# Attention scores of a cross-attention and FFN kernel: one fp32 matmul in place of three fp32r matmuls on split operands

## The chip, the cores and the metric

The kernel runs on one core of a Trainium2 chip. The metric is device time in microseconds (us), the median of several executions. Times inside the kernel come from one profiled execution. PE is TensorE, DVE is VectorE, ACT is ScalarE, POOL is GpSimd and SP is the engine that issues most transfers.

## The reference

```python
def attention(queries, keys, values, ...):        # 16 heads of 16
    q = (queries @ Wq + bq) ; k = (keys @ Wk + bk) ; v = (values @ Wv + bv)
    scores = einsum('bhld,bhsd->bhls', q, k) * 16 ** -0.5
    out = einsum('bhls,bhsd->bhld', softmax(scores), v)
    return out @ Wo + bo
def ffn(x, w_gate, w_up, w_down):                 # fp4(): blockwise FP4 quantize and dequantize, blocks of 16
    h = silu(fp4(x) @ fp4(w_gate).T) * (fp4(x) @ fp4(w_up).T)
    return fp4(h) @ fp4(w_down).T
x = x + tanh(g_xattn) * attention(layernorm(x), ctx, ctx, ...)
x = x + tanh(g_ffn) * ffn(layernorm(x), ...)
```

x is (2, 1024, 256) in fp32, the context (2, 77, 256), the FFN's inner width 704.

## The kernel before

The 2048 rows of x are 16 tiles of 128 rows, numbered n; the two batches take turns, so tile n uses the keys of batch n % 2. Every tile goes through the same stages: layernorm, transpose and query projection (`q_proj`), scores, softmax, transposes of the probabilities (`probs_T`), `values`, `attention_out`, the second norm and the quantization of x, `gate_up` in three column parts, the quantization of the hidden row, `hidden_T` and `down`. Most buffers have two copies.

Nothing is scheduled at run time. Each engine has a hand-written list of calls, several hundred long, and semaphores tie the lists together: `after=(s, v)` in a call on PE says which count must be reached before its PSUM bank may be written, and the helpers wait for their inputs themselves. The stages of several tiles are interleaved in these lists. `warm=k` puts k matmuls on zeros ahead of a call.

The scores of one tile come from two calls, `scores(n, 0)` and `scores(n, 1)`, of eight heads each. The queries stand transposed, 8 heads x 16 = 128 partitions per call, and the keys are masked per head into 8 x 77 = 616 columns. A call treats partitions 0 to 63 (four heads, 308 columns, PSUM bank 0 of `psS`) and partitions 64 to 127 (four heads, bank 1) as two halves of the array. Queries and keys are each split into a high part in the reduced format fp32r and the remainder, `qh + ql` and `kh + kl`, and each half runs three fp32r matmuls: `qh*kh` (L2018), `ql*kh` (L2020), `qh*kl` (L2022). `psS` has no second copy: the next call waits until ACT has read the last one (semaphore `s_ex`). After a call DVE takes the maxima of its eight heads (`maxima`, L880) and ACT makes the exponentials (`exps`, L368).

What the split needs: ACT writes `qh` from PSUM with the bias (`q_rounded`, L385, semaphore `q_hi`), then DVE reads the same PSUM bank and writes `ql` (`q_rest`, L874, semaphore `q_lo`), two instructions per tile; the bank is free for the next user when `q_lo` is counted. Once, at the start, DVE rounds and subtracts the keys (`keys_rounded` L781, `keys_rest` L785) and masks `kh` of batch 0 (`keys` L792), ACT masks `kh` of batch 1 (L332, eight instructions), and POOL masks `kl` of both (`keys_lo` L1705).

The other matmuls that the prediction speaks of: `values` (L2051) multiplies in fp32 with 32 stationary columns, so that each matmul uses one quarter of the array's columns; the source has 16 such matmuls per tile and the trace shows 32 instructions. `down` (L2106) has six full-size fp32 matmuls of 256 columns per tile. `gate_up` (L2081, L2082, L2086) is in fp32r. Transposes are L1912.

Of the kernel before, what the change touches and what calls it, by code (L numbers as in the profile page):

```python
# [39 lines left out]
ROWS_V = 8  # L40

# [28 lines left out]
def build(nc, x, ctx, g_x, g_f, Wq, bq, Wk, bk, Wv, bv, Wo, bo, Wg, Wu, Wd, ident_c, kmask_c, vmask_c, out):  # L70
    with ExitStack() as st:
# [3 lines left out]
        def sem(name):  # L75
            return st.enter_context(nc.semaphore(name))
# [54 lines left out]
        qh = sb("qh", [P, 2, KC, P], F32R)  # L131
        ql = sb("ql", [P, 2, KC, P], F32R)
# [50 lines left out]
        (s_fill, s_const, s_rows, s_cT, s_cTs, s_kT, s_kTs, s_ksp, s_kl, s_v, s_vs, s_vr, s_vb, s_tg,  # L183
         s_gbo) = [sem(n) for n in ("s_fill", "s_const", "s_rows", "s_cT", "s_cTs", "s_kT", "s_kTs", "s_ksp",
                                    "s_kl", "s_v", "s_vs", "s_vr", "s_vb", "s_tg", "s_gbo")]
        s_kh = [sem(f"s_kh{b}") for b in range(B)]
# [4 lines left out]
        (q_st, q_mv, q_ve, q_rstd, q_xn, q_xg, q_xnT, q_xnTs, q_q, q_hi, q_lo) = [  # L191
            sem(n) for n in ("q_st", "q_mv", "q_ve", "q_rstd", "q_xn", "q_xg", "q_xnT", "q_xnTs", "q_q", "q_hi", "q_lo")]
# [115 lines left out]
        def _(act):  # L308
# [18 lines left out]
            def keys(b):  # L327

                act.wait_ge(s_ksp, 1)
                act.wait_ge(l_kmask, 16)  # L330
                for hd in range(HPC):
                    ins = act.activation(kh[:, b, :, hd * S:(hd + 1) * S], kTh[:, :, b * S:(b + 1) * S].bitcast(F32),  # L332
                                         ACT.Copy, scale=kmask[:, hd:hd + 1])
                ins.then_inc(s_kh[b], 1)

# [43 lines left out]
            def q_rounded(n, bank):  # L379
# [63 lines left out]
            gate_tanh()  # L443
            xn_out(0, 0)
            q_rounded(0, 0)
            xn_out(1, 1)
            keys(1)
            values_out(0, 1)
            values_out(1, 1)
            exps(0, 0)  # L450
            exps(0, 1)
            q_rounded(1, 0)
            weights_c(0)
# [3 lines left out]
            weights_c(1)  # L457
            xn_out(2, 1)
# [1994 lines left out]
```

## Time and profile before

| | |
|---|---|
| median of 3 runs | 262.44 us (261.51 to 263.35) |
| profiled execution | 261.17 us |
| its span, first to last instruction | 259.4 us |
| outside the span | 1.8 us |
| busy PE / DVE / ACT / POOL | 94% / 89% / 71% / 56% |
| granted TensorE clock | 1.00 of full speed |

Busy shares are of the span. A matmul's busy time includes its way through the array, in which the next one already runs, so that PE counts as busy in short gaps too. The start-to-start distance of matmuls in a row is what one of them occupies.

### The profile page before, as it was taken

The page shows a single profiled execution, that of the slowest core. Times are in us where ns is not written, and L with a number is a line of the kernel's source. Part 1 is how long each engine was busy: PE and PEld are TensorE (multiplying, and loading weights), DVE is VectorE, ACT ScalarE, POOL GpSimd, SP SyncE. Part 2 cuts the span into 40 slices and gives each one's busy share as a digit, 9 for nine tenths or more (in the row PEclk, how much of TensorE's full clock was granted, in tenths as well). Part 3 has the DMA queues.
Part 4 walks back from the last instruction along what each step waited for, and adds up shares of the span by engine and source line. Part 5 has one row for each costly group of instructions (what it writes and reads, how often), then busy time and mean ns, then how long its engine had stood idle before and what let it go on. Part 6 is the DMA issues. An engine that isn't in the chain of part 4 may idle for free.

```text
span 259.4 us, 6137 instructions
## 1 busy us (share of the span) xinstructions
PE 244.8 (94%) x1881; PEld 194.0 (75%) x1881; DVE 230.6 (89%) x637; ACT 183.6 (71%) x790; POOL 144.2 (56%) x178
## 2 busy tenths in 40 slices
PE   7998989899998799998999999999999899999995
PEld 2665767567786678877888888888888687888884
DVE  2797998999999999999998988887998999989793
ACT  1179899899888799967998788579848653344431
POOL 0395956725226974587195719273755476436640
PEclk9999999999999999999999999999999999999999
DMA  5995000000000000000000000000000000000011
GB/s 116 327 374 162 1 3 0 3 1 4 1 3 1 0 3 3 3 6 16 20 3 3 5 18 20 4 21 1 18 4 24 0 24 0 20 23 20 20 42 43
DMA packets 9063, 8.82 MB, mean 34 GB/s; under 512 B 1580, under 2 KB 8519, under 8 KB 9031
## 3 DMA queue, kind: packets, MB, share of 16 engines
q1 hardware_dynamic: 7255, 7.63, 9.1%
q10 hardware_dynamic: 1776, 0.79, 1.2%
q8 instruction: 16, 0.26, 0.4%
q14 instruction: 16, 0.13, 0.2%
HBM read 6.33 MB, written 2.10 MB: 32 GB/s over the span
## 4 chain that ended last, share of the span: by engine, by line
PE 53%; DVE 28%; issue 6%; ACT 6%; POOL 4%; DMA 2%; SPq 0%; DVEq 0%; POOLq 0%; ACTq 0%
PE psO L2106 11%; PE psT L1912 9%; PE psG L2081 5%; PE psG L2086 4%; ACT probs L368 4%; PE psG L2082 4%; PE psO L1999 3%; PE psO L2051 3%; PE psO L2063 3%; DVE negmax L880 3%; PE psS L2018 3%; DMA wk<-in_L_xattn_Wk 2%; DVE ha L1015 2%; DVE tg L977 1%; DVE hm L993 1%
## 5 line engine op out<-in xcount | busy, mean ns | idle before, releaser
L368 ACT ACTIVATE probs<-psS,negmax 128x77 f32<-128x77 f32 x256 | 79.6, 340 | 9.0 <-DVE negmax L880 8.9
L368 ACT ACTIVATION_READ_ACCUMULATOR probs<-psS,negmax 128x1 f32 x256 | 56.9, 222 | 0.0
L2106 PE MATMUL psO<-wdT,hT 128*128 128x256 f32 x180 | 43.1, 381 | 0.1
L2081 PE MATMUL psG<-wgh,xqh 128*128 128x512 f32 (+1 forms) x96 | 41.1, 429 | 0.2
L1753 POOL TENSOR_TENSOR ha<-hc,ha 128x704 f32<-128x704 bf16 x15 | 23.5, 1568 | 27.7 <-DVE ha L1015 27.7
L2082 PE MATMUL psG<-wgl,xqh 128*128 128x512 f32 (+1 forms) x96 | 36.0, 375 | 0.0
L2106 PEld LDWEIGHTS psO<-wdT,hT 128*128 128x128 f32 x180 | 32.6, 190 | 4.3 <-issue 0.4
L394 ACT ACTIVATE pT<-psT 128x512 f32<-128x512 f32 (+1 forms) x48 | 26.3, 550 | 3.4 <-PE psT L1912 3.4
L880 DVE TENSOR_REDUCE negmax<-psS 128x8 f32<-128x616 f32 x32 | 25.3, 790 | 3.6 <-PE psS L2022 3.5
L2086 PE MATMUL psG<-wgh,xql 128*128 128x512 f32 (+1 forms) x96 | 28.4, 376 | 0.0
L441 ACT ACTIVATE th<-psG 128x256 f32<-128x256 f32 (+1 forms) x48 | 18.3, 381 | 12.8 <-PE psG L2086 12.6
L1912 PE MATMUL psT<-ident,probs 128*128 128x128 f32 x160 | 25.5, 277 | 0.9 <-ACT pT L394 0.4
L423 ACT ACTIVATE hT<-psT 128x256 f32<-128x256 f32 (+1 forms) x30 | 14.7, 499 | 15.9 <-PE psT L1912 15.8
L1681 POOL TENSOR_TENSOR ve<-mv,eps 128x1 f32<-128x1 f32 x32 | 8.0, 251 | 30.4 <-DVE mv L861 17.3
L1688 POOL TENSOR_TENSOR rstd<-ve,mhalf 128x1 f32<-128x1 f32 x32 | 22.4, 699 | 4.3 <-POOL ve L1681 0.2
L1748 POOL TENSOR_TENSOR ha<-h,hr 128x704 f32<-128x704 f32 x15 | 22.1, 1471 | 1.5
L1912 PEld LDWEIGHTS psT<-ident,probs 128*128 128x128 f32 x160 | 18.6, 141 | 5.4 <-issue 1.9
L1759 POOL TENSOR_TENSOR hq<-ha,hs 128x704 f32<-128x704 f32 x15 | 20.9, 1394 | 1.2
L2081 PEld LDWEIGHTS psG<-wgh,xqh 128*128 128x128 f32 x96 | 18.1, 188 | 3.9 <-DVE h L986 1.5
L977 DVE SCALAR_TENSOR_TENSOR tg<-th,psG 128x256 f32<-128x256 f32 (+1 forms) x48 | 18.5, 386 | 2.4 <-ACT th L441 2.2
L2063 PE MATMUL psO<-wo,attT 128*128 128x256 f32 x64 | 17.0, 388 | 3.6 <-DVE attT L896 3.6
L2086 PEld LDWEIGHTS psG<-wgh,xql 128*128 128x128 f32 x96 | 17.7, 188 | 3.2 <-DVE xql L969 0.4
(130 smaller groups left out, 599.6 us busy)
## 6 DMA issues: line engine op xcount, KB each, us to landing
out_x<-X SPq DMA_DIRECT2D x16, 128.0 KB, 1.7
X<-in_x SPq DMA_DIRECT2D x2, 512.0 KB, 10.0
wraw<-in_L_ffn_w_down SPq DMA_DIRECT2D x1, 704.0 KB, 10.2
wraw<-in_L_ffn_w_gate ACTq DMA_DIRECT2D x1, 640.0 KB, 8.9
wraw<-in_L_ffn_w_up SPq DMA_DIRECT2D x1, 640.0 KB, 8.6
vblk<-in_vmask SPq DMA_DIRECT2D x2, 320.0 KB, 8.0
X<-in_x SPq DMA_DIRECT2D x4, 128.0 KB, 6.1
X<-in_x SPq DMA_DIRECT2D x2, 256.0 KB, 9.9
```

The lines of the kernel that those rows point to most:

```text
L368: ins = act.activation(probs[:, p, column(hd):column(hd) + S], psS[:, g % 2, k * S:(k + 1) * S], ACT.Exp, bias=negmax[:, p, hd:hd + 1], ac ...
L394: act.activation(pT[:, n % 2, a * P:(a + m) * P], psT[bank][:, 0:m * P], ACT.Copy).then_inc(b_pTs, 1)
L880: dve.tensor_reduce(negmax[:, n % 2, 2 * k * GH:2 * (k + 1) * GH].rearrange("p (r h) -> p r h", r=2), psS[:, :, 0:GW].rearrange("p r (h s) ...
L1688: pool.tensor_tensor(out_[:, p:p + 1], ve[:, p:p + 1], mhalf[:, :], ALU.pow).then_inc(s_out, 1)
L1748: pool.tensor_tensor(blocks(ha[:, p]), blocks(h[:, p]), per_block(hr[:, p], HB), ALU.mult).then_inc(d_a, 1)
L1753: pool.tensor_tensor(ha[:, p], hc[:, p], ha[:, p], ALU.subtract).then_inc(d_r, 1)
L1912: ins = pe.transpose(o[:, k * P:(k + 1) * P], src[:, k * P:(k + 1) * P], ident[:, :])
L2063: ins = pe.matmul(psO[bank][:, 0:D], attT[:, n % 2, k * P:(k + 1) * P], wo[:, k, :], start=(k == 0), stop=(k == KC - 1))
L2081: pe.matmul(o, xqh[:, p, k], wgh[:, k, at:at + w], start=(k == 0), stop=False)
L2082: pe.matmul(o, xqh[:, p, k], wgl[:, k, at:at + w], start=False, stop=False)
L2086: ins = pe.matmul(o, xql[:, p, k], wgh[:, k, at:at + w], start=False, stop=(k == KC - 1))
L2106: ins = pe.matmul(psO[bank][:, 0:D], hT[:, n % 2, c * P:(c + 1) * P], wdT[:, c, :], start=(c == DOWN[0]), stop=(c == DOWN[-1]))
```

## The change

Queries and keys are no longer split. `q` and `km` are plain fp32 tensors; each half of a call is one fp32 matmul instead of three fp32r ones. The halves of 64 partitions and the two PSUM banks stay. `q_rest`, `keys_rounded`, `keys_rest`, ACT's `keys(1)` and POOL's `keys_lo` are gone; DVE masks `km` of batch 0 and POOL `km` of batch 1. PSUM banks of `q_proj` are free at `q_hi`. Apart from these, every engine has the same calls as before in another order (PE 304 calls before and after; matmuls on zeros 55 before, 52 after).

```diff
-        kTh = sb("kTh", [P, KC, B * S], F32R)
-        kTl = sb("kTl", [P, KC, B * S])
-        kh = sb("kh", [P, B, KC, HPC * S], F32R)
-        kl = sb("kl", [P, B, KC, HPC * S], F32R)
+        km = sb("km", [P, B, KC, HPC * S])
...
-        qh = sb("qh", [P, 2, KC, P], F32R)
-        ql = sb("ql", [P, 2, KC, P], F32R)
+        q = sb("q", [P, 2, KC, P])
...
-                    act.activation(qh[:, n % 2, k], psO[bank][:, k * P:(k + 1) * P], ACT.Identity,
+                    act.activation(q[:, n % 2, k], psO[bank][:, k * P:(k + 1) * P], ACT.Identity,
...
-            def q_rest(n, bank):
-                p = n % 2
-                done(dve, q_hi, KC, n)
-                for k in range(KC):
-                    dve.scalar_tensor_tensor(out=ql[:, p, k], in0=psO[bank][:, k * P:(k + 1) * P],
-                                             scalar=bqc[:, k:k + 1], in1=qh[:, p, k].bitcast(F32), op0=ALU.add,
-                                             op1=ALU.subtract).then_inc(q_lo, 1)
...
-            def keys_lo(b):
-
-                pool.wait_ge(s_ksp, 2)
+            def keys(b):
+
+                pool.wait_ge(s_kTs, KC)
...
                 done(pe, q_hi, KC, n, k + 1)
-                done(pe, q_lo, KC, n, k + 1)
-                halves = [(psS[:, r, 0:GW], slice(r * P // 2, (r + 1) * P // 2), slice(r * GW, (r + 1) * GW)) for r in range(2)]
-                for o, rs, cs in halves:
-                    pe.matmul(o, qh[rs, p, k], kh[rs, p, k, cs], start=True, stop=False)
-                for o, rs, cs in halves:
-                    pe.matmul(o, ql[rs, p, k], kh[rs, p, k, cs], start=False, stop=False)
-                for o, rs, cs in halves:
-                    pe.matmul(o, qh[rs, p, k], kl[rs, p, k, cs], start=False, stop=True).then_inc(s_sc, 1)
+                for r in range(ROW_TILES):
+                    rs, cs = slice(r * ROWS, (r + 1) * ROWS), slice(r * GW, (r + 1) * GW)
+                    pe.matmul(psS[:, r, 0:GW], q[rs, p, k], km[rs, p, k, cs], start=True, stop=True).then_inc(s_sc, 1)
...
             q_proj(0, 0, warm=2)
-            xn_T(1, 1, after=(s_kTs, 2), warm=2)
-            values_in(1, warm=2)
-            scores(0, 0)
-            q_proj(1, 0, after=(q_lo, 2))
+            scores(0, 0, warm=3)
+            xn_T(1, 1, after=(s_kTs, 2))
+            values_in(1)
+            q_proj(1, 0, after=(q_hi, 2))
```

The order moved everywhere. Three places follow; in these rows an instruction's name is output<-stationary and moving operand as the program has them, then its shape and how many stand in a row.

On PE at the start, from the first query projection (`psO<-xnT,wq`) on. Before:

```order
L1999 MATMUL psO<-xnT,wq 128x128 x4
L1907 MATMUL psT<-zero 128x512 x2
L1912 MATMUL psT<-ident,xn 128x128 x2
L1907 MATMUL psO<-zero 128x512 x2
L1946 MATMUL psO<-wv,ctxT 77x256 x2
...
L2018 MATMUL psS<-kh,qh 128x308 x2
L2020 MATMUL psS<-kh,ql 128x308 x2
L2022 MATMUL psS<-kl,qh 128x308 x2
```

After:

```order
L1952 MATMUL psO<-xnT,wq 128x128 x4
L1860 MATMUL psS<-zero 128x512 x3
L1969 MATMUL psS<-km,q 128x308 x2
L1865 MATMUL psT<-ident,xn 128x128 x2
L1899 MATMUL psO<-wv,ctxT 77x256 x2
```

The first scores stand ahead of the second tile's transpose and of the values' projection instead of behind them.

On DVE at the same place, from the masking of the keys on (`wm`, `ws` and `wr` are the first piece of weight quantization, `negmax` the maxima of the first scores). Before:

```order
L792 TENSOR_TENSOR kh<-kTh,kmask 128x616 x2
L785 TENSOR_TENSOR kTl<-kT,kTh 128x308
L867 TENSOR_SCALAR xn<-X,mv,rstd 128x256
L814 TENSOR_REDUCE wm<-wraw 128x64
L819 TENSOR_SCALAR ws<-wm 128x64
L821 RECIPROCAL wm<-ws 128x64
L825 TENSOR_SCALAR wr<-wm 128x64
L874 SCALAR_TENSOR_TENSOR ql<-psO,bqc,qh 128x128 x2
```

After:

```order
L772 TENSOR_TENSOR km<-kT,kmask 128x616 x2
L847 TENSOR_SCALAR xn<-X,mv,rstd 128x256
L852 TENSOR_REDUCE negmax<-psS 128x8
L794 TENSOR_REDUCE wm<-wraw 128x64
L799 TENSOR_SCALAR ws<-wm 128x64
L801 RECIPROCAL wm<-ws 128x64
L805 TENSOR_SCALAR wr<-wm 128x64
```

The first weight piece now stands behind the first maxima, which wait for PE and ACT.

On PE at `scores(15, 0)`, with `gate_up` ahead of it. Before:

```order
L2081 MATMUL psG<-wgh,xqh 128x512
L2082 MATMUL psG<-wgl,xqh 128x512
L2086 MATMUL psG<-wgh,xql 128x512 x2
L2018 MATMUL psS<-kh,qh 128x308 x2
L2020 MATMUL psS<-kh,ql 128x308 x2
L2022 MATMUL psS<-kl,qh 128x308 x2
L2051 MATMUL psO<-pT,vblk 32x128 x16
```

After:

```order
L2028 MATMUL psG<-wgh,xqh 128x512
L2029 MATMUL psG<-wgl,xqh 128x512
L2033 MATMUL psG<-wgh,xql 128x512 x2
L1969 MATMUL psS<-km,q 128x308 x2
L2053 MATMUL psO<-wdT,hT 128x256 x6
```

Six instructions of a call have become two; what follows it is `down` and no longer `values`.

## Rows read from the trace of the kernel before

**Rows 1.** Page, busy time, share of span and instructions per engine.

```profile
PE 244.8 (94%) x1881; PEld 194.0 (75%) x1881; DVE 230.6 (89%) x637; ACT 183.6 (71%) x790; POOL 144.2 (56%) x178
```

**Rows 2.** Windows: stretch, length, busy us of PE, PEld, DVE, ACT, POOL.

```profile
18.00:118.00 100.00, 93.08 (x817) 72.76 (x816) 94.56 (x262) 88.38 (x417) 59.81 (x77) 1.00 0.06 19
118.00:200.00 82.00, 81.26 (x650) 67.32 (x649) 74.08 (x216) 64.80 (x291) 48.00 (x59) 1.00 0.04 11
200.00:259.00 59.00, 54.51 (x341) 45.22 (x339) 50.57 (x133) 24.46 (x69) 28.66 (x27) 1.00 0.06 21
```

**Rows 3.** Page, the chain that ended last, shares of the span.

```profile
PE 53%; DVE 28%; issue 6%; ACT 6%; POOL 4%; DMA 2%; SPq 0%; DVEq 0%; POOLq 0%; ACTq 0%
```

**Rows 4.** PE groups by line and shape: count, busy us, mean ns, idle before.

```profile
L2106 PE MATMUL psO<-wdT,hT 128*128 128x256 f32 x180 | 43.1, 381 | 0.1
...
L2051 PE MATMUL psO<-pT,vblk 128*32 128x128 f32 x512 | 17.9, 277 | 0.0
...
L2018 PE MATMUL psS<-kh,qh 64*128 64x308 f32 x64 | 13.1, 405 | 0.8 <-ACT probs L368 0.5
```

**Rows 5.** PE in order of time at 184 to 192 us: start, length, count.

```profile
184.46 1.89 PE L2106 MATMUL psO<-wdT,hT 128*128 128x256 f32 x8
...
189.40 0.63 PE L2086 MATMUL psG<-wgh,xql 128*128 128x512 f32 x2
189.96 0.41 PE L2018 MATMUL psS<-kh,qh 64*128 64x308 f32 x2
190.21 0.30 PE L2020 MATMUL psS<-kh,ql 64*128 64x308 f32 x2
190.35 0.30 PE L2022 MATMUL psS<-kl,qh 64*128 64x308 f32 x2
190.58 1.12 PE L2051 MATMUL psO<-pT,vblk 128*32 128x128 f32 x32
191.63 1.56 PE L2106 MATMUL psO<-wdT,hT 128*128 128x256 f32 x6
```

**Rows 6.** DVE groups by line: count, busy us, mean ns, idle before.

```profile
L874 DVE SCALAR_TENSOR_TENSOR ql<-psO,bqc,qh 128x128 fp32r<-128x128 f32 x32 | 9.3, 331 | 1.1 <-ACT qh L385 1.1
...
L785 DVE TENSOR_TENSOR kTl<-kT,kTh 128x308 f32<-128x308 f32 x1 | 0.5, 470 | 0.0
...
L781 DVE CAST kTh<-kT 128x308 fp32r<-128x308 f32 x1 | 0.3, 288 | 0.0
```

**Rows 7.** Windows of line L874 alone (the queries' remainders).

```profile
18.00:118.00 100.00, 5.29 (x18) 1.00 0.06 19
118.00:200.00 82.00, 3.41 (x12) 1.00 0.04 11
```

**Rows 8.** Windows of line L2022 alone (two instructions per call of scores).

```profile
18.00:118.00 100.00, 5.44 (x36) 3.37 (x36) 1.00 0.06 19
118.00:200.00 82.00, 3.63 (x24) 2.24 (x24) 1.00 0.04 11
200.00:259.00 59.00, 0.30 (x2) 0.19 (x2) 1.00 0.06 21
```

**Rows 9.** All engines in order of time, 10 to 18 us.

```profile
10.22 1.50 DVE L792 TENSOR_TENSOR kh<-kTh,kmask 128x616 fp32r<-128x616 f32 x2
...
12.19 4.86 POOL L1705 TENSOR_TENSOR kl<-kTl,kmask 128x616 fp32r<-128x616 f32 x4 [1.48 <-DVE kTl L785]
...
12.35 1.21 DVE L814 TENSOR_REDUCE wm<-wraw 128x64 f32<-128x1024 f32 x1
...
12.66 0.62 ACT L385 ACTIVATE qh<-psO,bqc 128x128 fp32r<-128x128 f32 x2 [1.38 <-PE psO L1999]
...
16.62 0.41 PE L2018 MATMUL psS<-kh,qh 64*128 64x308 f32 x2
...
18.21 0.33 ACT L368 ACTIVATE probs<-psS,negmax 128x77 f32<-128x77 f32 x1 [0.84 <-DVE negmax L880]
```

More of the change, by code:

```diff
@@ L2177, in _ @@
[L2177 to L2187 removed]
+            values_rows(0, 0, 0, after_v=(q_hi, 4))
@@ new lines, in _ @@
+            scores(1, 0, warm=2)
+            xn_T(2, 1, after=(q_xnTs, 2))
+            values_rows(1, 1, 1, after_v=(s_vs, 2))
+            scores(1, 1, warm=3)
+            q_proj(2, 0, after=(s_vb, 1))
+            sums_T(0, 0, after=(b_pTs, 1))
+            probs_T(0, 1, 1, after=(q_xnTs, 3))
+            scores(2, 0, warm=10)
+            probs_T(0, 2, 1, after=(b_pTs, 2))
+            probs_T(1, 0, 0, after=(b_rcTs, 1))
+            weights_T(0, 0, after=(s_vb, 1), warm=2)
+            values(0, 1, after=(s_vb, 2))
@@ new lines, in _ @@
+            scores(9, 0)
+            probs_T(8, 1, 0, after=(b_pTs, 25))
+            q_proj(10, 0, after=(b_at, 8))
+            attention_out(7, 1, after=(b_x1, 7))
+            probs_T(8, 2, 0, after=(b_pTs, 26))
+            gate_up(4, 0, 1, after=(w_ds, 3))
+            scores(9, 1)
+            hidden_T(1, 0, 1, after=(c_lo, 5))
+            gate_up(4, 1, 0, after=(c_h, 12))
+            down(0, 0, 1, after=(b_x1, 8))
+            sums_T(8, 0, after=(b_pTs, 27))
+            down(0, 1, 1)
@@ new lines, in _ @@
+            gate_up(4, 2, 1, after=(c_h, 13))
+            scores(10, 0)
+            values(8, 0, after=(q_hi, 22))
+            xn_T(11, 1, after=(d_hTs, 3))
+            hidden_T(1, 1, 0, after=(b_rcTs, 9))
+            down(1, 0, 1, after=(d_out, 1))
+            x_T(5, 0, after=(d_hTs, 4))
+            attention_out(8, 0, after=(b_at, 9))
+            probs_T(9, 0, 1, after=(q_xnTs, 12))
+            probs_T(9, 1, 0, after=(c_lo, 6))
+            gate_up(5, 0, 0, after=(c_h, 14))
+            scores(10, 1)
@@ new lines, in _ @@
+            down(1, 1, 1)
+            hidden_T(2, 0, 1, after=(b_pTs, 28))
+            gate_up(5, 1, 1, after=(c_h, 15))
+            hidden_T(2, 1, 0, after=(b_pTs, 29))
+            xn_T(12, 1, after=(d_hTs, 5))
+            q_proj(11, 0, after=(b_x1, 9))
+            x_T(6, 0, after=(d_hTs, 6))
+            gate_up(5, 2, 0, after=(c_h, 16))
+            probs_T(9, 2, 1, after=(q_xnTs, 13))
+            gate_up(6, 0, 1, after=(c_h, 17))
+            scores(11, 0)
+            values(9, 1, after=(d_out, 2))
@@ new lines, in _ @@
+            down(2, 0, 0, after=(q_hi, 24))
+            hidden_T(3, 0, 0, after=(c_lo, 7))
+            sums_T(9, 1, after=(b_pTs, 30))
+            down(2, 1, 0)
+            probs_T(10, 0, 0, after=(d_hTs, 7))
+            probs_T(10, 1, 1, after=(b_rcTs, 10))
+            scores(11, 1)
+            sums_T(10, 0, after=(b_pTs, 31))
+            q_proj(12, 0, after=(d_out, 3))
+            x_T(7, 1, after=(b_pTs, 32))
+            xn_T(13, 0, after=(b_rcTs, 11))
+            gate_up(6, 1, 0, after=(c_h, 18))
@@ new lines, in _ @@
+            xn_T(15, 1, after=(b_pTs, 40))
+            sums_T(12, 0, after=(d_hTs, 12))
+            scores(14, 0)
+            values(12, 1, after=(b_x1, 12))
+            probs_T(13, 1, 1, after=(q_xnTs, 16))
+            x_T(9, 0, after=(b_rcTs, 13))
+            attention_out(12, 0, after=(d_out, 5))
+            gate_up(9, 0, 0, after=(c_h, 26))
+            sums_T(13, 0, after=(c_lo, 10))
+            down(5, 0, 1, after=(b_at, 13))
+            q_proj(15, 0, after=(b_x1, 13))
+            probs_T(13, 2, 0, after=(b_rcTs, 14))
```

1947 lines of the change are left out of this document (924 added, 1023 removed).

## The prediction

> **What bounds the kernel now.** I read the page first: PE is busy 94% of the span and DVE 89% [rows 1], so neither is plainly the bound and a mean does not decide. The chain of waits has 53% PE and 28% DVE in it [rows 3]: the bound changes hands. The windows say where. From 18 to 118 us DVE is busy 94.6 of 100 us and PE 93.1, of which a part is matmuls on their way out of the array; from 118 to 200 us PE is busy 81.3 of 82 us while DVE has 7.9 us free; from 200 to 259 us the last tiles' FFN drains with both between 86% and 92% [rows 2]. So time taken from DVE counts up to 118 us, and time added to PE counts from 118 to 200 us. Ahead of 18 us a chain runs through all engines to the first exponentials, which start at 18.21 us [rows 9]. ACT is never the bound over a whole stretch; POOL is busy 56% of it [rows 1].
>
> **PE: a call of scores.** Around the call at 189.96 us the two halves of each pair start together (two instructions, 0.41 us long together, one of them 0.405), the pairs follow after 0.25 and 0.14 us, and the next work starts 0.23 us after the last pair [rows 4, 5]. I split these 0.62 us: three passes of 0.14 us, 0.11 us of weights loaded in the open ahead of the second pair, 0.09 us on the way out. What an fp32 pass costs is shown by `down`: eight instructions of 256 columns last 1.89 us together and 0.38 us each, so one follows the other after (1.89 - 0.38) / 7 = 0.216 us [rows 4, 5]; for 308 columns that is 0.216 x 308 / 256 = 0.26 us. And it counts twice: `down` has 15 x 6 = 90 matmuls in the source and 180 in the trace [rows 4]. A half of 64 partitions is thus two instructions of 0.26 us, four per call.
>
> What the trace does not show is whether two such halves in fp32 run beside each other, when the program issues both instructions of one half and then both of the other. The ends: side by side, 0.11 + 2 x 0.26 + 0.09 = 0.72 us, that is +0.10 us per call; one after the other, 0.11 + 4 x 0.26 + 0.09 = 1.24 us, +0.62 us; with only the middle two overlapping, three passes, 0.98 us, +0.36 us. Below these, two passes at the fp32r pace of 0.14 us would give -0.14 us, which the fp32 pace of `down` speaks against. The nearest row is `values`: fp32, one quarter of the columns per matmul, its two instructions also issued one behind the other and often two matmuls in a row on the same quarter. Its 32 instructions of 128 columns leave PE for the next work after 191.63 - 190.58 = 1.05 us [rows 5]; one after the other at 0.108 us each they would need 3.5 us, four at a time 0.86 us. So all four quarters are in use, whatever the order of issue. I take +0.10 us per call. There are 18 calls from 18 to 118 us, 12 from 118 to 200 us, one behind [rows 8] and one ahead of 18 us: 32 x 0.10 = 3.2 us of PE, 1.2 us of it in the stretch that PE bounds.
>
> The Trainium skill bears on just this point. Its page "TensorE: Matmul & The Clock Gate" (Part 3, packing small matmuls) says that matmuls start and end strictly in program order and only weight loads are pulled ahead; taken literally the second half could not start before the first half's second instruction, which is the three-pass case, +0.36 us a call. Its page "TensorEngine Tiling (Array Packing)" (Tiling Modes) says that tiles work independently, which is the two-pass case. The 1.05 us of `values` sides with the second.
>
> **DVE: what goes.** `q_rest` is 32 instructions in pairs; their busy time by stretch is 5.29 us up to 118 us and 3.41 us from 118 to 200 us [rows 7]; the one pair left lies ahead of 18 us, where the same two instructions take 0.6 us. At the start 0.47 us of `keys_rest` and 0.29 us of `keys_rounded` go too [rows 6]. In the DVE-bound stretch 5.3 us come off the path; PE must fit in behind, with 18 x 0.10 = 1.8 us more, and it has 6.9 us of idle there by [rows 2] and more than that in distances, so I charge nothing. In the PE-bound stretch the 3.4 us only add to DVE's 7.9 us of idle: nothing. Should PE's cover be less than that, each 0.10 us of a call counts in full there too, 1.8 us at most. The step from `q_proj` to the scores also gets 0.6 us shorter, but the queries of a tile are projected a tile or so ahead of its scores, so I count nothing for it.
>
> **Banks.** The PSUM bank of `q_proj` is free one DVE pair earlier, which can only help. I put it at nothing, since PE already works without a gap from 118 us on [rows 2].
>
> **The start.** Now the first scores start at 16.62 us, although `qh` is ready at 12.66 + 0.62 = 13.28 us: POOL masks `kl` from 12.19 to 17.05 us, DVE first takes the weight maxima at 12.35 us, and PE has other work in front [rows 9]. Afterwards the call stands right behind the projection and needs only `q` and `km`; DVE masks `km` for 1.5 us from about 10 us, so it is ready by 11.7 us. The first scores can start at about 13.4 us, 3.2 us sooner, and so can the exponentials. Against it, DVE now waits for these scores with the whole first weight piece queued behind the wait: it has nothing from about 12.4 to 14.2 us, 1.8 us, which eats what it sheds there (0.76 us of keys and 0.6 us of the first remainder). The weight pieces reach POOL 1 to 2 us later, and the first `gate_up` hangs on them, but that is far behind. So the gain is 3.2 us if attention bounds the next 40 us and about 0 if DVE does; DVE's share is the larger later on, ACT's at first. I take 2.0 us. ACT also loses eight maskings of keys at the start; these lie on the way to the same exponentials and are in the 3.2 us.
>
> **The new order.** It moves nothing from one engine to another besides the above. The third place in the orders, around `scores(15, 0)`, has the same kind of neighbours: `gate_up` ahead, full-size fp32 behind. I can't price several hundred positions by rows; I put them at 0 with 3 us to each side.
>
> **Sum**, against the profiled execution of 261.17 us: start -2.0, up to 118 us -5.3, from 118 to 200 us +1.2, behind it +0.1, order 0: -6.0 us, 255.2 us. The median of the runs lies 1.27 us above the profiled execution, so 262.44 - 6.0 = 256.4 us.
>
> **Rivals.**
> *Three passes.* The halves overlap only in the middle, +0.36 us a call: +4.3 us from 118 to 200 us, +0.4 us behind it; before 118 us 18 x 0.36 = 6.5 us fill PE's 6.9 us of idle, DVE's 5.3 us then come off only in part, say 3. With the start, -2.0 - 3.0 + 4.7 = -0.3 us: 262.1 us, within 1%. For it: the program issues both instructions of one half first. Against it: the 1.05 us of `values` [rows 5]. The Trainium skill's rule of strict program order, in "TensorE: Matmul & The Clock Gate", Part 3, is this rival.
> *Four passes, slower.* The halves don't overlap at all, +0.62 us: +7.4 us from 118 to 200 us, +0.6 us behind it, 11.2 us before, of which 6.9 us are covered and the rest undoes DVE's gain to about -1: -2.0 - 1.0 + 8.0 = +5.0 us, 267.4 us. It decides from about +0.4 us per call on. For it: nothing but that no row shows fp32 in two row halves. Against it: fp32r pairs start together there.
> *The order takes nothing off.* DVE's free time is spread over waits that the new lists have in other places; PE-bound and DVE-bound stretches stay as long and only the start gains: 262.44 - 2.0 = 260.4 us.
> *The order gives more.* Work moves from the PE-bound stretch to the earlier one, so that the remainders count there too: another 3.4 us and the full 3.2 us at the start, 251.8 us or less.
>
> **How the numbers follow.** Forecast 54%, three passes 16%, four passes 7%, order takes nothing 11%, order gives more 12%. A measurement of this kernel can tell about 1%, 2.6 us, from no change, so faster means under 259.8 us and slower over 265.1 us. Faster: nearly all of the forecast (0.51), all of the last rival, a fifth of the two near zero: 0.68. Slower: the four passes, a quarter of the three, a little of the order: 0.14. The rest, 0.18, is within 1%. Range: the forecast's own is 252 to 260 us; to leave out no more than 2 in 10 it must reach over the three passes and the lower rival, 250 to 265.5 us.
>
> **What would show it.** In the changed kernel's trace a call should have four matmul records on 64 rows, two pairs 0.26 us apart or all four close together, and 0.7 us to the next work; 1.0 or 1.2 us there means one of the slow rivals. The first exponentials should start at 15 us. DVE should be busy about 220 us, 10 us less, and PE's stretch without idle should begin sooner and be no shorter. Wrong would be the whole if PE had no idle left from 18 us on, or if the calls of scores up to 60 us followed each other no faster than now.

## The result, and the profile after

| | before | after |
|---|---|---|
| median | 262.04 us (261.51 to 263.35) | 266.42 us (265.26 to 267.62, 4 runs) |
| profiled execution | 261.17 us | 265.26 us |
| its span | 259.4 us | 263.4 us |
| mean granted clock of its TensorE | 1.00 | 0.994 |

The changed kernel is 1.4% slower: ratio 1.0135, 95% interval 1.0075 to 1.0194. The forecast was 256.4 us, and the result lies above the range as well. (The median of before is here that of four runs, one more than in the table ahead of the prediction.)

Executions of one kernel differ in their mean granted TensorE clock, and "at full clock" below means those with a mean of at least 0.9985. Before's median of those is 261.2 to 261.5 us in every series; none of the four executions of the changed kernel is one. The clock does not explain all of the spread: in the last series before's twelve executions at full clock took from 260.85 to 264.14 us, so that differences of some tenths between medians of few executions are not told apart from chance.

The page of the changed kernel (busy us, share, instructions; then the granted clock in 40 slices) beside [rows 1]:

```profile
PE 248.3 (94%) x1809; PEld 190.7 (72%) x1814; DVE 226.5 (86%) x603; ACT 181.0 (69%) x782; POOL 138.2 (52%) x176
...
PEclk9999799999999999999999999999999999999999
```

DVE is 4.1 us less busy than before, not 10, and PE 3.5 us more. In windows of the changed kernel (length, then busy us of PE, PEld, DVE, ACT, POOL, the clock, DMA), which answer to [rows 2]:

```profile
18.00:118.00 100.00, 92.32 (x763) 68.72 (x766) 90.87 (x237) 86.45 (x406) 56.45 (x77) 0.98 0.07 21
118.00:200.00 82.00, 82.00 (x627) 66.06 (x625) 71.44 (x204) 62.89 (x279) 41.22 (x51) 1.00 0.03 11
```

DVE fell from 94.6 to 90.9 us in the first stretch, and the kernel got no shorter for it: DVE waits instead. What it waits for, in the changed kernel (us in total, times, longest), over the whole span and then from 18 to 118 us:

```profile
DVE negmax L852 <- PE psS L1969: 10.6, 15, 1.5
...
DVE negmax L852 <- PE psS L1969: 7.3, 10, 1.5
```

and in the kernel before, likewise:

```profile
DVE negmax L880 <- PE psS L2022: 3.5, 9, 0.8
...
DVE negmax L880 <- PE psS L2022: 2.8, 7, 0.8
```

From 18 to 118 us DVE is busy 3.7 us less and waits 4.5 us more for the scores; over the whole span this wait grew by 7.1 us.

The call of scores is as forecast. PE in order of time around one call of the changed kernel, which answers to [rows 5] (start, length, count):

```profile
187.10 0.79 PE L1969 MATMUL psS<-km,q 64*128 64x308 f32 x4
187.82 1.12 PE L1998 MATMUL psO<-pT,vblk 128*32 128x128 f32 x32
```

Four records, 0.79 us long together, and 0.72 us to the next work. The call at 28.7 us takes 0.93 us, while the clock is low. Their group, which answers to the rows of L2018 to L2022 in [rows 4]:

```profile
L1969 PE MATMUL psS<-km,q 64*128 64x308 f32 x128 | 25.5, 474 | 1.2 <-ACT probs L357 1.1
```

The start is as forecast too, up to its first step ([rows 9] before). All engines of the changed kernel in order of time, 12 to 15.3 us:

```profile
12.02 2.45 POOL L1659 TENSOR_TENSOR km<-kT,kmask 128x616 f32<-128x616 f32 x2
12.08 1.30 DVE L847 TENSOR_SCALAR xn<-X,mv,rstd 128x256 f32<-128x256 f32 x1 [0.45 <-POOL rstd L1642]
...
13.56 0.79 PE L1969 MATMUL psS<-km,q 64*128 64x308 f32 x4
...
15.22 0.33 ACT L357 ACTIVATE probs<-psS,negmax 128x77 f32<-128x77 f32 x1
```

But the lead doesn't last. Start of each call of scores, in us, from the timelines of the two kernels:

| call | (0,0) | (0,1) | (1,0) | (1,1) | (2,0) | (3,0) | (4,0) | (5,0) | (15,1) |
|---|---|---|---|---|---|---|---|---|---|
| before | 16.6 | 20.8 | 25.7 | 30.0 | 34.4 | 44.5 | 54.7 | 63.7 | 202.1 |
| after | 13.6 | 18.8 | 23.6 | 28.7 | 35.5 | 45.3 | 55.1 | 65.4 | 201.7 |

A lead of 3.0 us at the first call is a lag of 1.1 us at the fifth. The last column can't be read as a lead: the new order leaves more work behind the last scores, 14 `gate_up` and 15 `hidden_T` where the old one leaves 12 and 14. From the last call to the end of the span it is 57.3 us in before and 61.8 us in the changed kernel; it is 57.2 to 57.4 us in every kernel of the old order below, and 61.8 to 61.9 us in every one of the new. The chain of waits of the changed kernel in that stretch shows what a round is made of (start, length, what):

```profile
29.76 0.81 DVE negmax L852
...
30.59 0.76 ACT probs L357 x5
...
31.41 1.75 ACT probs L357 x11
...
33.65 1.89 PE psS L1860 x8
35.54 0.77 PE psS L1969 x4
```

From one call of scores the chain goes to the maxima, to 16 exponentials, back to PE, and on to the next call. In this round eight matmuls on zeros (L1860) stand in it too: they are the `warm=10` of `scores(2, 0)`, which write the scores' bank and so must wait for the exponentials. And the clock fell. Windows of the changed kernel:

```profile
24.00:27.00 3.00, 2.96 (x26) 2.48 (x22) 2.51 (x4) 2.14 (x12) 2.10 (x2) 1.00 0.09 30
27.00:30.00 3.00, 2.06 (x9) 0.90 (x10) 1.49 (x6) 2.10 (x8) 1.58 (x4) 0.86 0.00 0
30.00:33.00 3.00, 2.83 (x14) 2.57 (x13) 2.69 (x6) 2.41 (x16) 0.68 (x2) 0.57 0.00 0
```

The granted clock is 0.57 between 30 and 33 us, near the 1.2 GHz level, and a query projection of eight matmuls that takes 1.16 us at 11.8 us takes 2.08 us there.

Why the forecast's largest term is missing can be read in the kernel before. Its chain of waits from 18 to 118 us has `q_rest` (L874) in it three times only:

```profile
41.05 0.60 DVE ql L874 x2
...
96.42 0.49 DVE ql L874 x2
...
105.63 0.60 DVE ql L874 x2
```

That is 1.7 us, where the prediction took all 5.3 us of it off the path.

### The profile page after: what moved, and what is told of

Same layout as the page of the kernel before. It is cut to its first block, busy times and chain, and to the rows that moved or that the text cites. A ratio compares the mean times of both kernels' runs of the same rounds, so it can differ in the third digit from the quotient of the medians.

```text
span 263.4 us, 5949 instructions
## 1 busy us (share of the span) xinstructions
PE 248.3 (94%) x1809; PEld 190.7 (72%) x1814; DVE 226.5 (86%) x603; ACT 181.0 (69%) x782; POOL 138.2 (52%) x176
## 4 chain that ended last, share of the span: by engine, by line
PE 53%; DVE 27%; ACT 8%; issue 6%; DMA 3%; POOL 1%; SPq 1%; DVEq 0%; POOLq 0%; ACTq 0%
PE psO L2053 10%; PE psT L1865 9%; ACT probs L357 8%; PE psS L1969 7%; PE psG L2028 4%; PE psG L2029 4%; PE psG L2033 4%; PE psO L2010 4%; DVE negmax L852 3%; DMA wq<-in_L_xattn_Wq 3%; PE psO L1952 3%; PE psO L1998 3%; PE psS L1860 2%; DVE hm L965 2%; DVE h L958 2%
## 5 line engine op out<-in xcount | busy, mean ns | idle before, releaser
L357 ACT ACTIVATION_READ_ACCUMULATOR probs<-psS,negmax 128x1 f32 x256 | 57.2, 224 | 0.0
L383 ACT ACTIVATE pT<-psT 128x512 f32<-128x512 f32 (+1 forms) x48 | 26.3, 559 | 5.8 <-PE psT L1865 5.8
L1969 PE MATMUL psS<-km,q 64*128 64x308 f32 x128 | 25.5, 474 | 1.2 <-ACT probs L357 1.1
L1635 POOL TENSOR_TENSOR ve<-mv,eps 128x1 f32<-128x1 f32 x32 | 7.1, 222 | 33.4 <-DVE mv L841 17.6
L1713 POOL TENSOR_TENSOR hq<-ha,hs 128x704 f32<-128x704 f32 x15 | 22.0, 1468 | 1.3 <-PE psT L1865 0.5
L1642 POOL TENSOR_TENSOR rstd<-ve,mhalf 128x1 f32<-128x1 f32 x32 | 19.8, 618 | 4.3
L1702 POOL TENSOR_TENSOR ha<-h,hr 128x704 f32<-128x704 f32 x15 | 21.0, 1401 | 1.3
```

The costliest lines, as they stand in the source:

```text
L357: ins = act.activation(probs[:, p, column(hd):column(hd) + S], psS[:, g % 2, k * S:(k + 1) * S], ACT.Exp, bias=negmax[:, p, hd:hd + 1], ac ...
L383: act.activation(pT[:, n % 2, a * P:(a + m) * P], psT[bank][:, 0:m * P], ACT.Copy).then_inc(b_pTs, 1)
L1702: pool.tensor_tensor(blocks(ha[:, p]), blocks(h[:, p]), per_block(hr[:, p], HB), ALU.mult).then_inc(d_a, 1)
L1713: pool.tensor_tensor(blocks(hq[:, p, 0:I]), blocks(ha[:, p]), per_block(hs[:, p], HB), ALU.mult).then_inc(d_q, 1)
L1969: pe.matmul(psS[:, r, 0:GW], q[rs, p, k], km[rs, p, k, cs], start=True, stop=True).then_inc(s_sc, 1)
```

## The experiments

Two theories stand against each other at first. **The round bounds**: up to 118 us no single engine is the limit but the loop of scores, maxima, exponentials, so DVE work outside it is worth 1.5 to 2.5 us at most, and PE's longer call counts in full. **The order is at fault**: the arithmetic gains as forecast and the new order loses it again. Every kernel was timed next to the kernel before; n is the number of runs.

**The arithmetic alone (e1).** The changed kernel's helpers in the kernel before's lists; `q_rest`, `keys_rounded`, `keys_rest` and ACT's `keys(1)` struck out. The lines show its edit against the changed kernel.

```diff
-            scores(0, 0, warm=3)
-            xn_T(1, 1, after=(s_kTs, 2))
-            values_in(1)
+            xn_T(1, 1, after=(s_kTs, 2), warm=2)
+            values_in(1, warm=2)
+            scores(0, 0)
...
```

> The new arithmetic (one fp32 matmul per half, no splitting) with every engine's list in the order of the kernel before; POOL masks the keys of batch 1 where it masked their remainders. Theory A, the new order costs and the arithmetic is worth what the prediction said: DVE busy about 10 us less than before, a call of scores 0.72 us, time 256 to 258 us, 0.975 to 0.985 of the kernel before. Rival B, the fp32 scores themselves cost (a later maximum in each round of scores, maxima and exponentials, or a lower clock): time 264 us or more, like the changed kernel.

Measured: 263.57 us (263.23 to 263.86, n 10), ratio 1.0043 [1.0007, 1.0078]; at full clock 263.49. So the arithmetic alone is 2 us slower, not 6 faster: the order is not the main cause. Its calls of scores are 1.2 us later than before's at the first (17.8), 1.0 at 118 us and 2.1 at the last (204.2). The first 1.2 us come from the start. DVE and POOL in order of time:

```profile
10.12 2.53 DVE L772 TENSOR_TENSOR km<-kT,kmask 128x616 f32<-128x616 f32 x2
12.56 1.31 DVE L847 TENSOR_SCALAR xn<-X,mv,rstd 128x256 f32<-128x256 f32 x1
...
16.30 1.91 DVE L873 TENSOR_SCALAR gbo<-bo_b,tg 128x256 f32<-128x256 f32 x1
```

```profile
10.59 3.14 POOL L1659 TENSOR_TENSOR km<-kT,kmask 128x616 f32<-128x616 f32 x2
16.13 1.93 POOL L1669 TENSOR_TENSOR wa<-wraw,wr 128x1024 f32<-128x1024 f32 x1 [2.40 <-DVE wr L805]
```

POOL now masks its half of the keys at once, where before it waited for `kTl` until 12.19 us [rows 9], and DVE's masking beside it takes 2.53 us in place of 1.50, the `xn` behind it 1.31 in place of 0.41 us.

**The clock (e2).** The changed kernel, and eight more zeros in the thin stretch.

```diff
+            fill(psG[1], 4)
             scores(1, 0, warm=2)
...
+            fill(psT[0], 4, after=(b_pTs, 1))
             scores(1, 1, warm=3)
```

> The changed kernel with two groups of four matmuls on zeros more, ahead of scores(1, 0) and scores(1, 1), where PE waits for the exponentials and where the granted clock falls to 0.5 soon after. Theory C, that fall of the clock costs: the clock stays at 1.00 from 28 to 33 us, the call of scores at 35.5 us comes 1.5 to 2 us sooner and the whole is 1.5 to 2 us faster than the changed kernel. Rival: the clock comes back and the time stays within 0.5 us, because DVE bounds what follows.

Measured: 264.7 us (264.3 to 265.45, n 10), ratio 1.0085 [1.0045, 1.0126], and the clock 1.000 in all ten. Between the medians that is 266.4 - 264.7 = 1.7 us for the fall of the clock, less what the eight added zeros cost. It is not the same in every execution: of the changed kernel's four, two with a mean clock of 0.993 and 0.994 took 265.3 and 265.5 us, and two with 0.981 and 0.974 took 267.4 and 267.6 us. In the profiled executions it can hardly be seen: spans of 263.4 and 263.3 us, and the call expected 1.5 to 2 us sooner came 0.7 us sooner (34.75), of which the first call already had 0.5.

**The new order with the old arithmetic (e3).** Before's helpers with `q_rest`, the split of the keys and three passes, called in the new lists' order.

```diff
             q_proj(0, 0, warm=2)
-            xn_T(1, 1, after=(s_kTs, 2), warm=2)
-            values_in(1, warm=2)
-            scores(0, 0)
+            scores(0, 0, warm=3)
+            xn_T(1, 1, after=(s_kTs, 2))
+            values_in(1)
...
```

> The old arithmetic (three fp32r matmuls on split operands, remainders on DVE, keys masked on ACT and POOL) with the lists of the changed kernel; each remainder of queries stands where DVE was in the changed kernel's trace when the queries came out of PSUM. Theory A: the new order costs about 8 us and the arithmetic saves about 5, so this is the slowest of all, 270 to 273 us. Rival B: the order is worth as much as the old one, 262 to 265 us.

Measured: 271.41 us (270.43 to 275.56, n 4), ratio 1.0322 [1.0211, 1.0433]. That lies in the range of Theory A. The profiled execution took 275.56 us, with the clock at 0.5 from 27 to 39 us, and says little. But an execution of e3 with a mean clock of 0.994 took 270.45 us, and one of the changed kernel with the same mean 265.26 us. So in the new order the new arithmetic is 5 us faster than the old, while in the old order (e1) it is 2 us slower. The price of the arithmetic depends on the order, and the new order has no gain of its own with either. Why the old arithmetic suits the new order so badly is not shown; `q_rest` was placed in these lists by hand.

**`q_rest` by itself (e4).** The kernel before without `q_rest`; the second pass multiplies `qh` again. It leaves out the product of the queries' remainder.

```diff
-            q_rest(0, 0)
...
-                    pe.matmul(o, ql[rs, p, k], kh[rs, p, k, cs], start=False, stop=False)
+                    pe.matmul(o, qh[rs, p, k], kh[rs, p, k, cs], start=False, stop=False)
```

> The kernel before without the queries' remainders on DVE (32 instructions, 9.3 us busy); the second of the three fp32r matmuls reads the high part again in place of the remainder, so the time on PE is the same and that part of the scores is left out. Theory of the prediction, DVE bounds up to 118 us: 5.3 us faster than the kernel before, ratio 0.98. Rival, a chain bounds that holds only 1.7 us of these instructions up to 118 us: 1.5 to 2.5 us faster, ratio 0.991 to 0.994.

Measured: 261.52 us (259.45 to 264.21, n 12) against 262.6 for the kernel before timed beside it, ratio 0.9951 [0.9902, 0.9999]; at full clock 259.68 against 261.3. All 32 instructions together are worth 1.6 us, about what the chain had of them; the theory of the DVE bound falls.

**The fp32 call by itself (e5).** The kernel of e1 with `q_rest` put back and waited for.

```diff
+            def q_rest(n, bank):
...
                 done(pe, q_hi, KC, n, k + 1)
+                done(pe, q_lo, KC, n, k + 1)
```

> fp32 scores in the old order as in the first experiment, but DVE still writes the queries' remainders, which nobody reads, and the scores and the banks still wait for them. The price of the fp32 calls and of the new masking of keys without any time taken from DVE: by the chain theory 1.5 to 2.5 us slower than the first experiment (265 to 266 us); by the DVE-bound theory 5 us slower than it (268.5 us).

Measured: 265.17 us (264.31 to 268.5, n 12), ratio 1.0105 [1.007, 1.014]; at full clock 265.18. Against e1 `q_rest` is worth 1.7 us, the second measurement of it. Its calls of scores are later than before's by 1.4 us at the first, 2.1 us at 59 and at 112 us, 4.0 us at the last. From 112 to 202 us that is 1.8 us over 13 calls, of which the 0.10 us per call are 1.3. Over the same 13 calls e1 loses 1.2 us, and e6, e7, e9, e10 and e16 below 1.2, 1.2, 1.0, 1.0 and 1.1: e5 is the exception.

**The start (e6, e7).** e6 is e1 with POOL's masking held back until two tiles of `xn` are done. e7 is e6 with the first scores, maxima and exponentials early, as in the new order.

```diff
                 pool.wait_ge(s_kTs, KC)
+                pool.wait_ge(q_xn, 2)
                 pool.wait_ge(l_kmask, 16)
```

```diff
+            scores(0, 0, warm=2)
             xn_T(1, 1, after=(s_kTs, 2), warm=2)
             values_in(1, warm=2)
-            scores(0, 0)
...
```

> The first experiment with one wait more: POOL masks the keys of batch 1 only after DVE has normalized tile 1, so that both engines do not mask at the same time. In the first experiment DVE's masking took 2.53 us there against 1.50 us before, and its next instruction 1.31 us in place of 0.41. Theory: these two cause the 1.2 us by which everything came later; the first scores start at 16.6 us again and the time is 262.2 to 262.6 us. Rival: DVE is late for another reason and the time stays 263.5 us.

> The last one with the first scores, their maxima and exponentials moved to the front as in the changed kernel, scores(0, 1) ahead of the first values_rows, and ACT's second query ahead of the values; the rest in the old order. If the rounds of scores, maxima and exponentials bound up to 60 us, as their distance of 4.3 us says, the calls up to 59 us come 2.5 to 3 us sooner and the time is 259.5 to 260.5 us. If the weights or DVE take it back, the calls come sooner only up to 40 us and the time stays near 262.4 us.

Measured: e6 263.19 us (262.44 to 265.39, n 12), ratio 1.0024 [0.9987, 1.0061]; e7 263.5 us (263.04 to 264.24, n 12), ratio 1.0033 [1.0001, 1.0064]. At full clock 263.23 and 263.4. In e6 the calls come 0.6 to 0.7 us sooner than in e1, and 0.3 us of that is left in the time; the 262.2 to 262.6 us of the theory didn't come. The masking on DVE takes 1.50 us again and the `xn` 0.41, but in this execution both started later, behind a transfer of `x`. In e7, which also puts the second call ahead of the values' rows, the first call stands at 12.7 us and the second at 18.7, but the third at 27.2 (e6: 26.3). PE in order of time, e7 and then e6:

```profile
23.96 3.04 PE L1861 MATMUL psT<-zero 128*128 128x512 bf16 x10 [0.22 <-issue]
26.84 0.38 PE L1866 MATMUL psT<-ident,xn 128*128 128x128 f32 x2
27.15 0.79 PE L1970 MATMUL psS<-km,q 64*128 64x308 f32 x4
```

```profile
22.93 2.32 PE L1861 MATMUL psT<-zero 128*128 128x512 bf16 x10
25.96 0.44 PE L1866 MATMUL psT<-ident,xn 128*128 128x128 f32 x2 [0.71 <-DVE xn L847]
26.33 0.79 PE L1970 MATMUL psS<-km,q 64*128 64x308 f32 x4
```

The third call stands in PE's list behind the transpose of tile 2. In e6 PE waits 0.7 us for that tile's layernorm ahead of it. In e7's profiled execution the clock was at 0.67 and 0.76 from 21 to 27 us, and the ten zeros take 0.7 us longer; but there too `xn` is ready at 25.67 us only, so that the call could have come at about 26 us at best. The 4.4 us by which the first call was early bought nothing: at full clock e7 is at 263.4 and e6 at 263.2 us. The start's term of the sum falls.

**Where the clock falls (e8, e9).** Three of the eleven zeros of `xn_T(2, 1)` moved ahead of `scores(0, 1)`, in the kernel before (e8) and in e6 (e9).

```diff
+            fill(psT[0], 3, after=(q_xnTs, 1))
             scores(0, 1)
...
-            xn_T(2, 1, after=(q_xnTs, 2), warm=11)
+            xn_T(2, 1, after=(q_xnTs, 2), warm=8)
```

> The kernel before with three of the eleven matmuls on zeros ahead of tile 2's transpose moved to before scores(0, 1), into PE's wait for the first exponentials. In the profile of the fourth experiment the clock fell to 0.5 right after that wait. If the fall comes from it, no execution shows a mean clock under 0.999 and the median falls from about 262.6 to 261.3 us. Rival, the fall has another cause: as many executions at 0.993 or lower as in the kernel before, and no gain.

> The same move of three matmuls on zeros in the sixth experiment (fp32 scores, old order, POOL's masking later): the best fp32 version so far. Expected 262.5 to 263.2 us, every execution at clock 1.000, still 1 to 2 us above the split version with the same move, which is the cost of 32 calls of 0.10 us more less what the remainders' 1.7 us on the chain give back.

Measured: e8 264.26 us (261.05 to 265.84, n 12), ratio 1.0009 [0.996, 1.0058]; e9 262.98 us (261.79 to 266.0, n 12), ratio 1.0005 [0.9962, 1.0048]. Moving zeros didn't keep the clock: it was full in 2 of 12 and 7 of 12 executions, so that the theory falls. In e8's profiled execution it fell from 27 to 36 us; in e4's it had fallen from 21 to 30 us. At full clock e9 is at 262.3 us, 1.0 under e6; e8's two are at 261.1, as before's. Windows of e8:

```profile
24.00:27.00 3.00, 1.54 (x8) 0.53 (x6) 2.22 (x6) 2.90 (x18) 2.31 (x3) 1.00 0.05 17
...
30.00:33.00 3.00, 3.00 (x16) 3.00 (x16) 2.43 (x6) 1.71 (x11) 3.00 (x3) 0.50 0.01 3
```

**Price of the fp32 call without POOL's part (e10).** e5 with POOL's masking held back.

```diff
                 pool.wait_ge(s_kTs, KC)
+                pool.wait_ge(q_xn, 2)
```

> The sixth experiment with the remainders kept on DVE (written, not read, but waited for): against the kernel before only the fp32 calls differ, and the place where the keys are masked. If every call counts in full: +3.2 us, 264.5 us at clock 1.000, where the kernel before takes 261.3 us. If only the 12 calls of the PE-bound stretch count: +1.2 us, 262.5 us.

Measured: 263.82 us (263.35 to 266.65, n 12), ratio 1.0062 [1.0021, 1.0103]; at full clock 263.5, that is 2.3 us over before, beside 3.9 us for e5. So the calls, with the masking of the keys on other engines, cost about 2.3 us of the 3.2 us that 32 x 0.10 makes. Against e6, `q_rest` is here worth 0.3 us at full clock and 0.6 by the medians, less than the 1.6 and 1.7 above.

The traces of the old order say the same by stretch. From the fifth call (34 us) to the nineteenth (112 us) e5 and e10, with `q_rest`, lose 0.3 us on before; e1, e6, e7 and e9, without it, gain 0.3. So in that stretch the fp32 calls cost 0.3 us of the 14 x 0.10, and `q_rest` is worth 0.7; beside the split calls (e4) it is worth 1.4 there.

**Added, not moved (e11), and POOL held back in the new order (e12).** e11 is the kernel before with eleven zeros more; the last four of them overwrite the product of values and rows of batch 1. e12 is e2 with the `wait_ge` of e6.

```diff
+            fill(psT[0], 3, after=(q_xnTs, 1))
             scores(0, 1)
...
+            fill(psG[1], 4)
             scores(1, 0)
...
+            fill(psG[1], 4)
             scores(1, 1)
```

> The kernel before with eleven multiplications of zeros added ahead of three calls of scores (three before (0, 1), four before (1, 0), four before (1, 1)), none taken away or moved. One theory: the kernel before loses 1 to 4 us in those executions in which its TensorE is seen at half speed somewhere between 20 and 36 us, because the stretch ahead was thin; more work in the thin stretch keeps the full clock in nearly all executions, and the median comes to 261 to 262 us against 262 to 263.4 for the kernel before (ratio 0.992 to 0.999). Rival: the added zeros stand in TensorE's strict order ahead of work that others wait for (11 x 0.22 us), the rounds start later, and the median is 263 us or more. Second rival: the clock falls at another place, as it did when three zeros were only moved, and nothing is won.

> The changed kernel in its own new order, with the eight zeros added ahead of scores(1, 0) and scores(1, 1), and GpSimd's masking of the second half of the keys held back until two tiles of xn are done, so that it doesn't run beside VectorE's first steps. With the zeros alone it took 264.7 us, 1.2 us above the fp32 arithmetic in the old order. If this surplus comes from the start, where VectorE's instructions are longer while GpSimd works (1.30 in place of 0.41 us), the time comes to 263.2 to 263.9 us. If it comes from the order behind it (14 in place of 12 calls of gate_up stand behind the last scores), it stays at 264.3 to 265 us and only the first calls are sooner.

Measured: e11 265.75 us (262.74 to 267.6, n 6), ratio 1.0138 [1.0074, 1.0201]; e12 264.7 us (264.16 to 266.22, n 12), ratio 1.0086 [1.0047, 1.0125]. At full clock e11 is at 265.15 us (3 of 6). In its profiled execution, the fastest (262.74 us), the zeros delay the call (1, 1) by 1.4 us (31.4 against 30.0), and every call from there to the last is 1.3 to 1.5 us late (203.5 against 202.1), and so is the span (260.8 against 259.4). A delay put into PE's list at 30 us is thus carried to the end undiminished, which is the expectation's first rival; in three of the six executions the clock fell as well, its second. e12 shows that POOL's masking is not what the new order costs; its expectation's other reading, the two `gate_up` more behind the last scores, is in keeping with it but wasn't tried by itself.

**The zeros behind the exponentials (e13 to e16).** The row that was left is PE of e2 in order of time (in brackets the idle time ahead and its cause):

```profile
32.72 2.10 PE L1860 MATMUL psS<-zero 128*128 128x512 bf16 x9 [2.01 <-ACT probs L357]
34.75 0.79 PE L1973 MATMUL psS<-km,q 64*128 64x308 f32 x4
```

PE waits 2.0 us for the exponentials and then runs 2.1 us of zeros ahead of `scores(2, 0)`. e13 puts them on a free bank, e14 leaves out four smaller ones as well, e15 (from before) and e16 (from e6) leave out the six that stand so in the old order.

```diff
+            fill(psG[0], 9)
-            scores(2, 0, warm=10)
+            scores(2, 0)
...
-            scores(3, 0, warm=3)
+            scores(3, 0)
...
-            scores(4, 0, warm=1)
+            scores(4, 0)
```

```diff
-            scores(2, 1, warm=4)
+            scores(2, 1)
...
-            scores(3, 1, warm=2)
+            scores(3, 1)
```

> The changed kernel in its new order with the eight added zeros (264.7 us), and one edit: nine of the ten zeros in scores(2, 0), which stood on the scores' bank and so behind the wait for the exponentials, now go ahead of the call to a bank that is free, where they run during that wait. Theory: the 2.1 us of zeros in the open were on the path; scores(2, 0) starts 1.9 us sooner (32.9 in place of 34.8 us), and the time comes to 262.8 to 263.5 us, which would be the whole of what the new order cost. Rival: something else is late next (VectorE's weight quantization or layernorm), the calls catch up within two rounds and the time stays at 264.3 to 265 us. Second rival: the clock falls, and the time is 266 us.

> As the run before, and the three zeros of scores(3, 0) and the one of scores(4, 0), which also stand behind a wait for the exponentials, are left out. Theory: another 0.6 to 0.9 us sooner at 45 us, 262.0 to 262.8 us. Rival: they were hidden, and nothing moves.

> The kernel before, with the four zeros of scores(2, 1) and the two of scores(3, 1) left out; they stand on the scores' bank behind the wait for the exponentials. In its trace they take 0.8 and 0.4 us ahead of the calls at 39.6 and 50.1 us. Theory (rounds bound the kernel up to 60 us, and TensorE's start times are carried on): about 1.2 us sooner at 50 us and 0.8 to 1.2 us at the end, 260.0 to 260.5 us in executions at full clock against 261.2. Rival: another wait takes their place, 261.0 to 261.5 us.

> The same six zeros left out in the fp32 arithmetic in the old order with GpSimd's masking held back (263.2 us). Theory: 262.0 to 262.5 us. Rival: 263.0 to 263.5 us.

| | median (n 12 each) | ratio | at full clock |
|---|---|---|---|
| e13 | 264.8 (263.36 to 266.15) | 1.0091 [1.0048, 1.0135] | 263.9 (6 of 12) |
| e14 | 264.2 (263.38 to 265.52) | 1.0054 [1.0017, 1.0092] | 264.1 (8 of 12) |
| e15 | 261.88 (259.19 to 264.36) | 0.9947 [0.9903, 0.9992] | 261.7 (7 of 12) |
| e16 | 261.51 (260.6 to 263.34) | 0.9944 [0.9904, 0.9985] | 261.0 (8 of 12) |
| before | 263.57 (260.85 to 266.16, n 35) | | 261.4 (12 of 35) |

e13 at full clock is 0.8 us under e2, half of what was expected. `scores(2, 0)` does start 1.4 us sooner (33.3), but at the next call 0.2 us of that are left (38.84 against 39.06), before the clock falls in this execution. PE of e13:

```profile
31.25 1.89 PE L1860 MATMUL psG<-zero 128*128 128x512 bf16 x8
33.32 0.79 PE L1973 MATMUL psS<-km,q 64*128 64x308 f32 x4 [0.19 <-ACT q L374]
...
38.84 0.79 PE L1973 MATMUL psS<-km,q 64*128 64x308 f32 x4 [1.64 <-ACT probs L357]
```

In e14 the theory failed: nothing came of the four smaller ones. In e16 six zeros less gave 2.2 us at full clock against e6 (263.2 to 261.0), more than both theories had; of the two profiled executions it is 0.5 us shorter only. By the medians it beats the kernel before, whose clock is lower in 23 of its 35 executions; at full clock the two are level within what can be told (261.0 against 261.4). e15 beats before by the medians too, but at full clock the theory's 260.0 to 260.5 didn't come (261.7, from 259.2 to 262.1). The fair comparison is e16 against e15, which leaves out the same zeros: 261.0 against 261.7 us at full clock, 261.5 against 261.9 by the medians. So the fp32 call can be had at no cost in time that these runs can tell, but not with the gain that was forecast.

## Why the prediction was wrong

The forecast's sum was -6.0 us. Measured is +4.4 us between the medians (266.42 against 262.04), and +5.1 us against before at full clock (261.3), to which the steps below refer:

| step | forecast | measured |
|---|---|---|
| fp32 calls | +1.3 us (18 of 32 charged at nothing) | +2.3 (e10) to +3.9 (e5), both with the keys' masking moved |
| `q_rest` off the path | -5.3 | -1.6 (e4), -1.7 (e1 against e5), -0.3 (e6 against e10) |
| start | -2.0 | 0 (e7), and in the new order the 3.0 us lead is gone by 35 us; in e1 the first call is 1.2 us later, which e5's price holds |
| order | 0 | +1.2 (e2 against e1), with eight zeros more |
| clock | not in the sum | +1.7 (after against e2), with eight zeros less |

3.9 - 1.7 + 1.2 + 1.7 = +5.1 us: these are the differences from before to e5, to e1, to e2 and to the changed kernel, so that they add up by themselves and the sum proves nothing. It is one way through the kernels; with e3 in it the arithmetic would be worth -5 us and the order more than +5.

**The step that failed most is "DVE: what goes".** It read DVE's 94.6 of 100 us [rows 2] as the bound of the stretch and took 5.3 us off. PE at 93.1 us stood beside it, and the chain [rows 3] had DVE at 28% and PE at 53%. Two engines stood near 95% and neither at 100%, and the chain passed between them; the chain of that one stretch had 1.7 us of `q_rest`, and the runs gave 1.6 and 1.7. That row could have been read before.

**"I charge nothing" for the 18 calls up to 118 us was wrong too, by less.** PE's idle time is no store from which added work can be taken: e11 shows that 1.4 us put into PE's list at 30 us are still there at the end. But of the 0.10 us per call little arrived: in e5 0.7 us from 18 to 112 us, where all of them would be 1.8.

**The PE-bound stretch was right**: forecast +1.2 us, and 1.0 to 1.2 us came in six kernels with the fp32 call, 1.8 in e5.

**The call itself was right**: 0.72 us, in two pairs. Each call of the changed kernel is two records at the same time and two more 0.36 us later, and no call takes 0.98 or 1.24 us, so the rivals of three and four passes fall. The Trainium skill's page "TensorE: Matmul & The Clock Gate" (Part 3, packing small matmuls) says that matmuls start and end strictly in program order. The trace disagrees with it for two fp32 halves of 64 rows, if the two instructions of a half are issued one behind the other as in the source; the order of issue itself is not in the trace. The Trainium skill's page "TensorEngine Tiling (Array Packing)" (Tiling Modes) says that tiles work independently, and the trace agrees: the second record of each pair starts 0.01 us behind the first.

**The start** was right as far as it went: first scores at 13.56 us (forecast 13.4), first exponentials at 15.22 (15). What it was worth was wrong. The prediction named both ends, 3.2 us and 0, and took 2.0; e7 shows 0, since the third call stands behind a transpose that needs tile 2's layernorm. A cost was missed there: some DVE instructions get longer while POOL works, 0.76 us of shed key work against 1.0 us on the masking and 0.9 us on `xn` in e1, and 0.9 us on `xn` in the changed kernel.

**The order** was put at 0 with 3 us to each side, and the 1.2 us lie in that. 0.8 us of them is the zeros of `scores(2, 0)` behind the exponentials (e13, at full clock); the other 0.4 us is within what these runs can tell. That holds for the new arithmetic alone; with the old one the order costs several us (e3). The direction of "the order gives more" was wrong, and "the order takes nothing off" had the start's gain but not the rest.

**The clock** was in no step. The profiled execution of before had 1.00 throughout, and nothing was said on whether the new order's thinner stretch would keep it.

The condition given for "the whole is wrong" was met: the calls up to 60 us follow each other no faster than before, from the first to the tenth 46.8 us (13.6 to 60.4) against 42.6 (16.6 to 59.2). What stays open: why e5 loses 1.8 us behind 112 us where the others lose 1.0 to 1.2, why `q_rest` is worth 0.3 us beside a late POOL and 1.7 without, why the arithmetic is worth 5 us in the new order, and why six zeros less gave 2.2 us in e16 but nothing at full clock in e15.

## What to carry to other kernels

Busy shares of two engines that are both near 95% did not show here which of them bounds: read the chain of waits of that very stretch, and price an instruction by how often it stands in it. The start of one stage can't be compared between two orders that leave different work behind it. Work that is moved earlier is worth something only if what the second and third round wait for is also earlier. Zeros that keep the clock up belong on a bank that is free, ahead of the wait and not behind it.

## What the hardware showed

- Some DVE instructions get longer while POOL works: the masking of 2 x 616 columns takes 1.50 us alone and 2.53 us beside POOL's, `xn` of 256 columns 0.41 and 1.31 us. `gbo` shows how it comes about: it starts at 16.69, 17.01 and 16.30 us in before, e6 and e1 and takes 0.51, 1.14 and 1.91 us, and each time it ends 0.15 us behind the instruction that POOL had running (17.05, 18.00 and 18.06 us). So its length hangs on where POOL's instruction ends. Others keep their length beside POOL: the reduction `wm` takes 1.21 us with POOL's masking beside it (before) and 1.21 us behind its end (e1).
- DVE's busy time fell by 4.1 us only, not by the 10 us of what was struck out. Two groups that the change does not touch became longer: `xs` 5.9 to 8.5 us, `hc` 5.3 to 7.0 us. How much of that is POOL's doing was not tried.
- Two fp32 matmuls on 64 rows each run side by side: 0.72 us for 2 x 308 columns, as fast as one alone by the 0.216 us per 256 columns of `down`.
- Adding eight zeros between 22 and 28 us kept the clock full in 22 of 22 executions (e2, e12) of the changed kernel. Adding eleven in before did in 3 of 6 only (e11), and moving three in 2 of 12 (e8). In e13 the clock fell at 39 to 45 us, at 0.71 and 0.72, around a wait of PE for the exponentials; with the same eight zeros it was full in 6 of 12 executions there. What decides it, these runs don't settle.
